# Loading the experts' weights over 128 partitions in a graph-attention and mixture-of-experts kernel

**Profile.** One profiled execution on the slowest core, in us unless ns is written; L12 is line 12 of the kernel. 1 busy time (PEld: TensorE's weight loads), 2 busy tenths in 40 slices (PEclk: granted clock), 3 DMA queues, 4 the chain that ended last, 5 costly groups with the idle time before them and its releaser, 6 DMA issues.

```text
span 804.4 us, 17246 instructions
## 1 busy us (share of the span) xinstructions
PE 619.9 (77%) x5815; PEld 530.8 (66%) x5815; DVE 569.5 (71%) x1395; ACT 460.6 (57%) x729; POOL 359.5 (45%) x470
## 2 busy tenths in 40 slices
PE   4537899999999979579999992007999989979700
PEld 3426788888888868468888882005887877767500
DVE  4869888989989768898787880014989976623613
ACT  3858977877877634767757650005778456545300
POOL 2324544535533213225125560016676527777771
PEclk9859999999999998799999997556999999989955
DMA  9956698899896000004000010002100144243534
GB/s 159 82 53 56 63 88 74 78 94 77 80 96 58 5 0 1 15 1 67 15 1 26 31 51 24 24 32 73 34 25 5 55 103 127 78 123 91 201 98 134
DMA packets 51060, 50.23 MB, mean 62 GB/s; under 512 B 7927, under 2 KB 43831, under 8 KB 50999
## 3 DMA queue, kind: packets, MB, share of 16 engines
q0 software_dynamic: 23040, 26.26, 28.1%
q1 hardware_dynamic: 27000, 21.87, 11.0%
q10 hardware_dynamic: 960, 1.31, 0.6%
HBM read 85.90 MB, written 13.85 MB: 124 GB/s over the span
## 4 chain that ended last, share of the span: by engine, by line
PE 19%; POOL 10%; DVE 8%; DMA 7%; issue 5%; SPq 5%; ACT 3%; POOLq 0%; DVEq 0%; ACTq 0%
PE PS L1283 13%; POOL ys L1632 8%; DMA mask<-in_L_ffn_W 6%; SPq L1061 5%; PE PS L1676 2%; PE PS L1697 2%; DVE work L241 1%; ACT work L249 1%; DVE work L1171 1%; DVE work L1137 1%; POOL xs L570 1%; ACT work L1328 1%; DVE work L1190 1%; DVE X L1823 1%; POOL mask L1536 1%
## 5 line engine op out<-in xcount | busy, mean ns | idle before, releaser
L1283 PE MATMUL PS<-V,work 128*128 128x258 f16 x4048 | 460.7, 275 | 93.3 <-DVE work L1190 60.7
L1283 PEld LDWEIGHTS PS<-V,work 128*128 128x128 fp8e4 x4048 | 394.5, 98 | 156.9 <-issue 101.0
L249 ACT ACTIVATE work<-s_row,s_big 128x512 uint8<-128x512 f32 (+1 forms) x254 | 201.6, 863 | 117.3 <-DMA s_row<-s_rows 59.7
L241 DVE TENSOR_SCALAR work<-s_row,neg_s 128x512 uint8<-128x512 f32 (+1 forms) x258 | 166.7, 648 | 55.8 <-DMA s_row<-s_rows 54.3
L1171 DVE TENSOR_TENSOR work<-mask,work 128x512 uint32<-128x512 uint32 x128 | 93.3, 729 | 54.2 <-PE PS L1283 29.9
L206 POOL DMA_DIRECT2D raw<-in_adj x128 | 70.5, 554 | 79.7 <-DVE turned L215 59.0
L1190 DVE TENSOR_TENSOR work<-mask,work 128x512 uint32<-128x512 uint32 x126 | 93.7, 743 | 0.1
L570 POOL DMA_INDIRECT xs<-mask x64 | 65.2, 1019 | 33.0 <-issue 17.4
L1480 POOL TENSOR_TENSOR work<-work 128x258 f32<-128x258 f32 x56 | 44.1, 795 | 66.5 <-ACT work L1328 66.2
L224 ACT ACTIVATE mask<-turned 128x2048 uint16 (+2 forms) x36 | 61.7, 1714 | 19.1 <-DVE turned L215 19.1
L1328 ACT ACTIVATE work<-PS,AC 128x258 f32<-128x258 f32 x128 | 51.8, 473 | 30.0 <-PE PS L1283 26.3
(11 more groups left out here) (209 smaller groups left out, 619.4 us busy)
## 6 DMA issues: line engine op xcount, KB each, us to landing
raw<-in_adj POOLq DMA_DIRECT2D x128, 128.0 KB, 6.7
mask<-xs SPq DMA_DIRECT2D x80, 64.5 KB, 1.9
V<-ys SPq DMA_DIRECT2D x8, 512.0 KB, 4.6
s_row<-s_rows SPq DMA_DIRECT2D x14, 256.0 KB, 6.5
X<-in_x SPq DMA_DIRECT2D x8, 256.0 KB, 4.9
mask<-in_L_ffn_W SPq DMA_DIRECT2D x2, 1016.0 KB
out_x<-X ACTq DMA_DIRECT2D x20, 64.0 KB
xs<-raw SPq DMA_DIRECT2D x2, 516.0 KB
```

The costliest lines, as they stand in the source:

```text
L241: last = nc.vector.tensor_scalar(gate8[j % 2][:, :, s], s1_row[:, w % 2, :], neg_s2[:, SUB * j + s:SUB * j + s + 1], float(ONE_BYTE), ALU. ...
L249: last = nc.scalar.activation(gate8[j % 2][:, :, s], s1_row[:, w % 2, :], ACT.Relu, scale=BIG, bias=s2_big[:, SUB * j + s:SUB * j + s + 1])
L1283: last = nc.tensor.matmul(acc(ib, m), lhs[:, s, ib * P:ib * P + P], V[m][:, SUB * j + s, :], start=(j == 0 and s == 0), stop=(j == PANELS ...
```

**Timings so far.**

| what | us |
|---|---|
| median of 3 runs | 806.19 (805.05 to 806.84) |
| the profiled execution, its own time | 806.34 |
| its span | 804.4 |
| TensorE busy | 619.9 (77%) |
| VectorE busy | 569.5 (71%) |
| ScalarE busy | 460.6 (57%) |
| GpSimd busy | 359.5 (45%) |
| TensorE's wait before L1283, between 440 and 545 us | 54.5, once |
| GpSimd's wait at L1536 for the load of the weights | 61.7, once |
| SyncE's wait at L1060 for GpSimd's memset at L1530 | 25.7, once |
| 500 to 520 us: all engines busy | 0.00 |
| the same: DMA share and rate | 0.07, 24 GB/s |
| the 24 matmuls at 543.06 us (L1283) | 5.32 |
| ScalarE's first copy of results (L1747) begins, then lasts | 660.19, 0.58 |

**Computes.**

```python
x = x + _L0_gnn_ref(_layernorm(x), adj, W, a)        # attention over the 4096 x 4096 mask
x = x + _L0_ffn_ref(_layernorm(x), weight, bias)
x = x + _L1_gnn_ref(_layernorm(x), adj, W, a)        # attention again
x = x + _L1_ffn_ref(_layernorm(x), Wg, bg, bias, W1, b1, W2, b2)

# _L1_ffn_ref
gate_logits = x_flat @ Wg + bg + bias
topk_vals, topk_idx = jax.lax.top_k(gate_logits, 2)
topk_w = jax.nn.softmax(topk_vals, axis=-1)
combine = (jax.nn.one_hot(topk_idx, 8) * topk_w[..., None]).sum(axis=1)
h = jax.nn.relu(jnp.einsum('td,edh->teh', x_flat, W1) + b1)
y = jnp.einsum('teh,ehd->ted', h, W2) + b2
out = jnp.einsum('ted,te->td', y, combine)
```

**Patch.** W1 and `W1_last` load over all 128 partitions, after the masks of panel 2 rather than after GpSimd's memset, which goes; the bias is loaded into partition 127 after the subtraction. W1 and W2 have a semaphore each. Each part of the token tiles has one tile less (47 and 31 in place of 48 and 32; at most so many can hold tokens), so the last group of each part has three. The ranks of panel 5 are made ahead of the first group's hidden product instead of after it, in another bank of PSUM.

```diff
-PART_TILES = tuple(2 * len(r) * SUB + E for r in PART_PANELS)
+PART_TILES = tuple(2 * len(r) * SUB + E - 1 for r in PART_PANELS)
+PART_GROUPS = tuple((n + SUB - 1) // SUB for n in PART_TILES)
...
                     if layer == 1 and w == 4:
 
                         by_row = We1.rearrange("e d h -> d e h")
-                        sp.wait_ge(row_zero, 1)
-                        sp.dma_start(W1_in[0:LAST_F], by_row[0:LAST_F]).then_inc(experts_loaded, 16)
-                        sp.dma_start(W1_in[LAST_F:F], be1.rearrange("(o e) h -> o e h", o=1)).then_inc(experts_loaded, 16)
-                        sp.dma_start(W1_last[0:LAST_F], by_row[LAST_F:F].to_broadcast((LAST_F, E, HID)))\
-                            .then_inc(experts_loaded, 16)
+                        sp.wait_ge(masks_ready, PANELS * 3)
+                        sp.dma_start(W1_in, by_row).then_inc(W1_loaded, 16)
+                        sp.dma_start(W1_last, by_row[LAST_F:F].to_broadcast((P, E, HID))).then_inc(W1_loaded, 16)
                     if layer == 1 and w == 5:
                         sp.wait_ge(W1_less, SUB)
+                        sp.dma_start(W1_in[LAST_F:F], be1.rearrange("(o e) h -> o e h", o=1)).then_inc(W1_loaded, 16)
...
-                    act.wait_ge(experts_loaded, 16 * (3, 5)[w - 5])
                     if w == 5:
-                        act.wait_ge(W1_less, SUB)
+                        act.wait_ge(W1_loaded, 16 * 3)
+                    else:
+                        act.wait_ge(W2_loaded, 16 * 2)
...
-                        if w == 3:
-                            pool.wait_ge(masks_ready, PANELS * 3)
-                            pool.wait_ge(summed_ready, w)
-                            nc.gpsimd.memset(W1_last[96:P], 0.0).then_inc(row_zero, 1)
-                            pool.wait_ge(row_zero, 1)
                         if w == 4:
-                            pool.wait_ge(experts_loaded, 16 * 3)
+                            pool.wait_ge(W1_loaded, 16 * 2)
...
+            def tiles_of(g):
+                return min(SUB, TILE_BASE[part_of(g)] + PART_TILES[part_of(g)] - SUB * g)
...
-                    for s in range(SUB):
+                    for s in range(tiles_of(g)):
                         nc.gpsimd.indirect_dma_start(
...
                 pe.wait_ge(weights_low, 2)
+                pe.wait_ge(acc_out, 4 * PANELS + 3)
+                ranks(pe, FIRST, lambda a, b: PS[:, 5, a:b])
                 for g in range(SLOT_GROUPS):
...
                     if g == 0:
                         pe.wait_ge(acc_out, 4 * PANELS + 4)
-                        ranks(pe, FIRST, lambda a, b: PS[:, 7, a:b])
                         turn_panel(pe, FIRST + 1, 6)
...
+                ranks_out(act, FIRST, PS[:, 5, 0:(SUB + 1) * E])
                 for g in range(SLOT_GROUPS):
...
                     if g == 0:
-                        ranks_out(act, FIRST, PS[:, 7, 0:(SUB + 1) * E])
                         panel_in(act, FIRST + 1, 6)
```

More of the change, by code:

```diff
@@ L74 @@
 PART_TOKENS = tuple(len(r) * PW for r in PART_PANELS)
-PART_TILES = tuple(2 * len(r) * SUB + E for r in PART_PANELS)
+PART_TILES = tuple(2 * len(r) * SUB + E - 1 for r in PART_PANELS)
+PART_GROUPS = tuple((n + SUB - 1) // SUB for n in PART_TILES)
 PART_ROWS = tuple(E * (n + P) + E * P for n in PART_TOKENS)
 PART_BASE = (0, PART_ROWS[0])
-TILE_BASE = (0, PART_TILES[0])
-SLOT_TILES = sum(PART_TILES)
+TILE_BASE = (0, SUB * PART_GROUPS[0])
+SLOT_TILES = SUB * sum(PART_GROUPS)
 ROWS_KEPT = 3
-SLOT_GROUPS = SLOT_TILES // SUB
-GROUPS_FIRST = PART_TILES[0] // SUB
+SLOT_GROUPS = sum(PART_GROUPS)
+GROUPS_FIRST = PART_GROUPS[0]
 @dataclass
@@ L1027, in attention_stage @@
                 consts_chain = stage_sem(L + "consts_chain")
-                experts_loaded = stage_sem(L + "experts_loaded")
+                W1_loaded = stage_sem(L + "W1_loaded")
+                W2_loaded = stage_sem(L + "W2_loaded")
                 experts_scaled = stage_sem(L + "experts_scaled")
@@ L1031, in attention_stage @@
                 table_chain = [stage_sem(f"{L}table_chain{k}") for k in range(2)]
-                row_zero = stage_sem(L + "row_zero")
                 W1_less = stage_sem(L + "W1_less")
@@ L1068, in next_row @@
                                          We2.rearrange("e (b p) f -> p e b f", b=HB)[:, 4 * h:4 * h + 4])\
-                                .then_inc(experts_loaded, 16)
+                                .then_inc(W2_loaded, 16)
                 if layer == 1:
@@ L1596, in load_rows @@
                     base = GROUPS_FIRST * part
-                    for g in range(base, base + PART_TILES[part] // SUB):
+                    for g in range(base, base + PART_GROUPS[part]):
                         _, rows = nc.values_load_multi_w_load_instructions(
-                            row_i[0:1, SUB * g:SUB * g + SUB], engines=(nc.sync.engine,), min_val=0,
+                            row_i[0:1, SUB * g:SUB * g + tiles_of(g)], engines=(nc.sync.engine,), min_val=0,
                             max_val=sum(PART_ROWS) - P, skip_runtime_bounds_check_because="counted on the chip")
-                        for s in range(SUB):
+                        for s in range(tiles_of(g)):
                             sp.dma_start(xsb[:, g, s, :], xs[bass.ds(rows[s], P), :]).then_inc(xs_in[g], 16)
@@ L1644, in columns_of @@
                 _, at_cols[g] = nc.values_load_multi_w_load_instructions(
-                    col_i[0:1, SUB * g:SUB * g + SUB], engines=(nc.tensor.engine,), min_val=0,
+                    col_i[0:1, SUB * g:SUB * g + tiles_of(g)], engines=(nc.tensor.engine,), min_val=0,
                     max_val=(E - 1) * HID, skip_runtime_bounds_check_because="counted on the chip")
             def turn_rows(pe, g):
-                pe.wait_ge(xs_in[g], 16 * SUB)
+                pe.wait_ge(xs_in[g], 16 * tiles_of(g))
                 if g:
@@ L1686, in down @@
                         pe.wait_ge(y_in, g)
-                    for s in range(SUB):
+                    else:
+                        pe.wait_ge(ranks_in, FIRST + 1)
+                    for s in range(tiles_of(g)):
                         if s == 2 and ahead < SLOT_GROUPS:
@@ L1791, in destinations @@
                     for g in range(a, b):
-                        dve.wait_ge(xs_in[g], 16 * SUB)
-                    cols = slice(SUB * a, SUB * b)
+                        dve.wait_ge(xs_in[g], 16 * tiles_of(g))
+                    cols = slice(SUB * a, SUB * (b - 1) + tiles_of(b - 1))
                     brought = xsb[:, a:b].rearrange("p g s c -> p (g s c)").bitcast(F32)\
                         .rearrange("p (t c) -> p t c", t=SUB * (b - a))
-                    link(nc.vector.tensor_copy(code_i[:, cols], brought[:, :, F]))
+                    link(nc.vector.tensor_copy(code_i[:, cols], brought[:, 0:cols.stop - cols.start, F]))
                     nc.vector.tensor_scalar(ids[:, 0, cols], code_i[:, cols], E - 1, None, ALU.bitwise_and)
```

**Outcome.** The kernel now needs 7.8% less time.

The changed kernel takes 743.42 us (741.93 to 745.24, 4 runs), the kernel before 806.52 us in the same runs; the ratio is 0.9221, 95% interval 0.9196 to 0.9246. The span falls from 804.4 to 741.9 us.

The account below looks back on a forecast made before the run. The prediction took the experts' weight load, which stalls TensorE, and GpSimd's gapless row of indirect stores at the end to bound the kernel: 806.2 - 61 - 5 = 740 us, range 733 to 748.

Parts of the forecast that it names:

- 61 us from the load of the experts' weights: Load of W1 and its last row: 54.5 us of stall, 2.6 us of half-clock matmuls and 3.9 us in panel 5 go.
- 5 us from the tail: GpSimd's indirect stores at the end: 2.5 us from two stores less and about 2.5 us from an earlier start.
- The expectation that 128 partitions spread over all queues: The two 1,016 KB loads, on one engine of sixteen at about 24 GB/s, would spread over all queues with 128 partitions.
- a 256 KB broadcast: Existing transfer that lands in 6.5 us, used to put the two megabyte loads at about 55 us at most, probably half.
- The fallback: If both loads stayed as narrow as now, their earlier start would still gain some 25 us.
- The stall: TensorE's 54.5 us wait, with panel 5's row queued behind the weight loads, should go whole.
- Panel 5's own gain: Panel 5 took 34.9 us from drain to drain, panel 6 31.0; the difference, another 3.9 us, was counted as gain.
- two stores less: In the tail, GpSimd issues indirect stores without a gap, one each 1.27 us; two fewer give 2.5 us.
- an earlier start of GpSimd's row of stores: In the tail, ranks ahead of the first hidden product start the row about 2.5 us earlier, all on the path.
- GpSimd's lag: In the tail, it was to hide TensorE's first group beginning about 0.5 us later.

**Why the prediction was right, and where it was off.**

The prediction was 740 us by two terms: 61 us from the load of the experts' weights, and 5 us from the tail. The measured time is 743.4 us, inside its range; the direction and the mechanism of the large term held, while the terms came out at 59.3 and 2.8 us (in the profiled executions, together with 0.4 us that lay ahead of both, the 62.5 us of the span).

The main cause of the gain is the number of DMA engines that carry the load. With 127 partitions the two 1 MB loads ran at 24 GB/s and a DMA share of 0.07, one engine of sixteen. SyncE was held behind them for 40.5 and 43.1 us, so the row of scores of panel 5, which it issues next, came late, and TensorE stood 54.5 us. Cutting the very same loads of the kernel before into 112 and 15 partitions, with nothing else changed, took the time from 808.0 to 747.5 us; loading 127 partitions in the changed kernel raised it from 743.4 to 782.9.

The expectation that 128 partitions spread over all queues held: SyncE issued both loads in 1 us and GpSimd did not wait. The two loads were put at 55 us at most, by a 256 KB broadcast, and probably half of that; they took some 10, from 426.1 to 436.1 us. The fallback was that narrow loads would still gain some 25 us by starting earlier. The changed kernel with narrow loads gained 807.99 - 782.91 = 25.1 us, but 2.7 of them came in the tail, from the rest of the change, so the earlier start was worth some 22.

The 61 us were close partly by luck: for panel 4 an under-sized stall and a cost left out nearly cancel (57.1 us forecast, 57.4 measured).

- The stall was under-sized. It was taken as TensorE's idle 54.5 us and 2.6 us of matmuls at half clock, 57.1 in all. Panel 4 took 92.3 us before, and 30.2 us once neither the load nor GpSimd's subtraction held it up, so the two together had cost 62.1 us. The 54.5 us are one engine's wait; after it the other engines had a chain of their own to work off. GpSimd's subtraction of 5.75 us began only at 539.58 us, when the load had landed, ScalarE's normalising waited for GpSimd until 547.94, and it could close the panel only at 553.72, 5.3 us after TensorE's last matmul, where it takes 2.2 in the kernel after. The wait, the slow matmuls and these 3.1 us make 60.2; no run isolates the rest.
- What the sum left out is what the removed wait uncovered. The same subtraction now runs beside VectorE's work in panel 4, holds its small operation for 4.81 us instead of 0.17, and makes the panel 34.9 us long instead of 30.2. Before, it ran within the stall's end, where it lengthened four large operations of VectorE by 3.5 us in all. With the subtraction cut to 4 of each 512 columns, the panel took 30.2 us and the kernel 0.9164 of the kernel before's time instead of 0.9221. So 4.7 us were given back, and 57.4 remained in panel 4.
- Panel 5's own gain was put at 3.9 us and is 1.9. The 34.9 us were read between rows that don't answer to each other: ScalarE closes a panel by two pairs of copies, and the sum began at the first pair of one panel (551.71) and ended at the second of the next (586.63). From second to second it is 32.9.

The tail, everything behind panel 6's last copies, was put at 5 us and brought 2.8: 2.5 us for two stores less, and 2.5 for an earlier start of GpSimd's row of stores by making panel 5's ranks (the places of its tokens among those of each expert) ahead of the first hidden product. The two stores, at 1.27 us each, are 2.5 of the 2.8, as forecast. The step that failed is the one that counted the earlier start as time on the path. The row did start earlier, 35.8 us behind panel 6's last copies instead of 38.5, so 2.7 us; 16 stores later GpSimd needed the places of panel 6's tokens. Before, VectorE had these at 675.36 us and GpSimd came to them at 676.93, 1.6 us of slack in a row that looked as if it never waited. After, GpSimd was there at 613.9, the places were ready at 616.4, and its next store began at 617.27, which is 59.3 us behind panel 6's copies, exactly as before (676.93 - 617.64). The 1.6 us of slack were used up in two parts. With the ranks ahead, TensorE's first hidden product began 34.3 us behind panel 6's copies instead of 33.5, and the places of panel 6 came 58.4 us behind them instead of 57.7; the forecast had this delay hidden by GpSimd's lag. Another 0.9 us passed between the places and the store, for which the trace names no cause. With the ranks put back behind the first product, the places came at 57.7 us again and the tail took 184.1 us instead of 183.9.

**What to carry to other kernels.**

Look at the partition count of every DMA: a DMA share near 0.07 for a large load says that one engine carries it, and 127, or any count without a divisor near 16 (of those up to 16), should be padded to 128 or cut into parts such as 112 and 15. Put the price of a stall as the panel's or stage's length before against its undisturbed length, not as one engine's wait, and ask what ran unseen within it and will then stand beside other work. Before counting an earlier start of a saturated engine as a gain, look for the next input that it will reach and how long before its use that was ready.

**What the runs showed of the hardware.**

A DMA of 127 partitions moved 24 GB/s, one of 122 48 GB/s, and those of 112 and 15 together 248. Five rows went over five engines and fifteen over fifteen. While such a narrow load is in the queue, the issuing engine itself is held: SyncE stood 40.5 and 43.1 us behind the loads of 127 partitions, 17.7 and 22.2 us with those of 122, and about 1 us with 112 or 128.

VectorE's operation of 0.17 us lasted 4.81 us beside four consecutive GpSimd tensor-tensor operations, and 2.13 us in the next panel beside two of them (2.28 us together). It was not let in between them. Four large VectorE operations beside the same four subtractions went on, each in 1.00 to 1.75 us instead of 0.51 to 0.69, and the subtractions took 5.75 us instead of 4.93.
